# Quantised attention as one program of 24 units, and a token scan with its chunk-end passes moved into later sweeps

## The reference, cut to the two stages that change

The model embeds tokens and runs four layers of attention and feed-forward over 2 x 333 rows of 192. The change touches the attention of layer 0, a scan over tokens whose weights take a gradient step at every token, and that of layer 2, an integer attention.

## Time and profile before

| what | before |
|---|---|
| median of 3 runs (lowest to highest) | 2081.57 us (2081.52 to 2082.36) |
| the profiled execution: own time, span | 2083.92 us, 2082.1 us |
| busy: PE, DVE, ACT, POOL | 1445.4, 1267.7, 788.5, 486.7 us |
| sweeps of the scan (executions of the `z` line, L1117) | 336 |
| one sweep, from the start of `z` to the next: sweep 0 of a chunk; sweep 4 | 2.44 us (461.72 to 464.16); 2.27 us (471.41 to 473.68) |
| one unit of the attention, first exponential pass to the next | 9.21 us (1478.90 to 1488.11) |

### The profile page before, as it was taken

The page is one execution under the profiler, slowest core; times in us unless marked ns, Lnnn a source line. Parts: engine busy times, 40 slices in busy tenths (PEclk is TensorE's granted clock), DMA queues, the critical chain, the costliest instruction groups (busy, mean ns, idle before and its releaser), DMA issues. The chain is left out here.

```text
span 2082.1 us, 29433 instructions
## 1 busy us (share of the span) xinstructions
PE 1445.4 (69%) x7404; PEld 997.7 (48%) x7404; DVE 1267.7 (61%) x6154; ACT 788.5 (38%) x2507; POOL 486.7 (23%) x846
## 2 busy tenths in 40 slices
PE   4678888888888888844899559842212378455885
PEld 3355555555555555533566348732212368234563
DVE  3267777777777777756455341259879522566443
ACT  0234444444444444410222112158768311253452
POOL 6211121221222111200465200001011023100485
PEclk8689999999999999965899769965555579655897
DMA  4610000000000000042233500200000013700144
GB/s 89 148 65 2 2 2 2 2 2 2 2 2 2 2 2 2 2 125 56 36 48 47 125 0 23 69 0 1 0 0 0 1 51 100 200 1 11 32 56 63
DMA packets 64367, 71.58 MB, mean 34 GB/s; under 512 B 14173, under 2 KB 54091, under 8 KB 64037
## 3 DMA queue, kind: packets, MB, share of 16 engines
q1 hardware_dynamic: 47679, 52.11, 10.0%
q0 software_dynamic: 15424, 16.30, 5.3%
q10 hardware_dynamic: 1102, 1.35, 0.2%
HBM read 56.25 MB, written 13.48 MB: 33 GB/s over the span
## 5 line engine op out<-in xcount | busy, mean ns | idle before, releaser
L957 PE MATMUL ps<-idle 128*128 128x512 bf16 x1536 | 393.1, 383 | 1.6 <-PEq L67 1.6
L929 POOL TENSOR_TENSOR ttt_pz<-ttt_z,g_row 126x64 f32<-126x64 f32 x336 | 119.1, 354 | 630.2 <-DVE ttt_z L1117 623.3
L1012 ACT ACTIVATE ttt_junk_a<-ttt_z 126x65 f32<-126x65 f32 x336 | 87.0, 259 | 431.5 <-DVE ttt_z L1117 431.5
L997 PE MATMUL ps<-ttt_q,ttt_lhs 126*126 126x65 f32 x672 | 143.2, 295 | 103.3 <-ACT ttt_lhs L1019 80.2
L957 PEld LDWEIGHTS ps<-idle 128*128 128x128 bf16 x1536 | 155.3, 110 | 108.0 <-issue 6.8
L997 PEld LDWEIGHTS ps<-ttt_q,ttt_lhs 126*126 126x126 f32 x672 | 100.5, 188 | 183.8 <-ACT ttt_lhs L1019 183.0
L1117 DVE SCALAR_TENSOR_TENSOR ttt_z<-ps,z 126x64 f32<-126x64 f32 x336 | 97.7, 291 | 139.9 <-PE ps L999 139.9
L999 PE MATMUL ps<-ttt_zw,ttt_lhs 126*126 126x65 f32 x672 | 146.6, 300 | 0.3
L1019 ACT ACTIVATE ttt_lhs<-inner,ttt_r 126x126 f32<-126x126 f32 x320 | 128.1, 400 | 5.2 <-DVE ttt_r L1046 0.2
L2464 PE MATMUL ps<-qa_vb,qa_pt 111*111 111x16 bf16 x216 | 24.2, 243 | 147.4 <-ACT qa_pt L2534 147.4
L999 PEld LDWEIGHTS ps<-ttt_zw,ttt_lhs 126*126 126x126 f32 x672 | 100.4, 189 | 32.7 <-DVE ttt_zw L1057 0.5
(11 more groups left out here) (623 smaller groups left out, 3534.5 us busy)
## 6 DMA issues: line engine op xcount, KB each, us to landing
swiglu_w<-in_L_ffn_mlp_w_dram SPq DMA_DIRECT2D x16, 576.0 KB
w<-in_L_ffn_W_dram SPq DMA_DIRECT2D x8, 768.0 KB
swiglu_w<-in_L_ffn_mlp_w_dram SPq DMA_DIRECT2D x2, 2304.0 KB
w<-in_L_ffn_W_dram SPq DMA_DIRECT2D x8, 576.0 KB
gn_w<-in_L_ffn_fc_w_dram SPq DMA_DIRECT2D x16, 288.0 KB, 9.0
gn_w<-in_L_ffn_fc_w_dram SPq DMA_DIRECT2D x1, 4608.0 KB, 26.4
w<-in_L_ffn_W_dram SPq DMA_DIRECT2D x8, 384.0 KB
ttt_rows<-outr SPq DMA_DIRECT2D x102, 5.2 KB
```

The costliest lines, as they stand in the source:

```text
L929: G.tensor_tensor(pz[:, 0:HD], z, g2_row[:, :], ALU.mult).then_inc(pz_ready, 1)
L957: mm(k.ps[:, 1, :], k.idle[:, 0:128], k.idle[:, :], start=True, stop=True)
L997: mm(z_bank, lhs[:, :], q_[:, :], start=True, stop=False)
L1012: nc.scalar.activation(junk_a[:, :], zs[:, 0:HD + 1], ACT.Square, scale=HD ** -0.5, accum_out=v[:, :]).then_inc(v_ready, 1)
```

```diff
@@ scan, POOL
-                        if i < 3:
-                            if i == 0 and c:
-                                pool.wait_ge(ge_ready, c)
-                                pool.wait_ge(state_mm, 2 * c)
-                            js = slice(2 * i, 2 * i + 2)
-                            G.tensor_tensor(eg[:, js, :], ge[:, :].unsqueeze(1).broadcast_to([RJ, 2, HD]),
-                                            member[:, js].unsqueeze(2).broadcast_to([RJ, 2, HD]), ALU.mult).then_inc(spread, 1)
-                        elif i < 6:
+                        if 3 <= i < 6:
@@ scan, PE
-                        if i == 0:
+                        if i == 1:
                             if c:
                                 pe.wait_ge(gd_ready, c)
                             mm(zq_b[0:RJ, 0:HD], inner_q[n][:, :], gd[:, :], start=False, stop=True).then_inc(zq_ready, 1)
                         elif i in (4, 5):
                             half = i - 4
-                            pe.wait_ge(spread, 3 * (c + 1))
+                            pe.wait_ge(spread, NJ * c + 3 * (half + 1))
@@ scan, ACT
-                        if i == 11:
+                        if i == 0:
+                            nc.scalar.copy(z0[p][:, :], z).then_inc(z0_ready, 1)
+                        elif i in (2, 3):
+                            if i == 2 and c:
+                                act.wait_ge(ge_ready, c)
+                                act.wait_ge(state_mm, 2 * c)
+                            for j in range(3 * (i - 2), 3 * (i - 1)):
+                                nc.scalar.activation(eg[:, j, :], ge[:, :], ACT.Copy, scale=member[:, j:j + 1]).then_inc(spread, 1)
+                        elif i == 11:
...
-                        elif i == 3:
+                        elif i == 1:
                             if c:
                                 act.wait_ge(zq_base, NJ * c)
@@ scan, DVE
-                        V.reciprocal(r2[:, :], v[:, :]).then_inc(r2_ready, 1)
+                        V.reciprocal(r2[m % 2][:, :], v[:, :]).then_inc(r2_ready, 1)
...
-                        V.tensor_scalar(zw[:, :], zs[:, 1:HD + 2], w[:, :], r2[:, :], ALU.mult, ALU.mult).then_inc(zw_ready, 1)
+                        V.scalar_tensor_tensor(zw[:, :], zs[:, 1:HD + 2], w[:, :], r2[m % 2][:, :].broadcast_to([RJ, HD + 1]), ALU.mult, ALU.mult
+                                               ).then_inc(zw_ready, 1)
                         if i == 0:
-                            step(V.tensor_copy(z0[p][:, :], z))
+                            if c:
+                                dve.wait_ge(zq_ready, c)
+                                step.wait()
+                                V.tensor_scalar(gd[:, :], gh[:, 0:HD], gh[:, HD:HD + 1], r2[1 - m % 2][:, :], ALU.add, ALU.mult).then_inc(gd_ready, 1)
+                            dve.wait_ge(z0_ready, c + 1)
                         elif i == 1:
+                            if c:
+                                dve.wait_ge(spread, NJ * c)
+                                dve.wait_ge(gd_ready, c)
+                                V.tensor_scalar(ge[:, :], gd[:, :], eta[n], None, ALU.mult).then_inc(ge_ready, 1)
+                        elif i == 2:
                             dve.wait_ge(zq_ready, c + 1)
-                            step(V.bn_stats(st6[:, :], zq_b[0:RJ, 0:HD]))
-                        elif i == 2:
-                            step(V.bn_aggr(mv[:, :], st6[:, :]))
+                            step.start(V.bn_stats(st6[:, :], zq_b[0:RJ, 0:HD]))
                         elif i == 3:
+                            step.wait()
+                            step.start(V.bn_aggr(mv[:, :], st6[:, :]))
+                        elif i == 4:
+                            step.wait()
                             V.tensor_scalar(mv[:, 1:2], mv[:, 1:2], TTT_EPS, None, ALU.add).then_inc(zq_var, 1)
...
                         elif i == C - 1:
-                            dve.wait_ge(zq_ready, c + 1)
-                            dve.wait_ge(spread, 3 * (c + 1))
+                            if c:
+                                dve.wait_ge(gd_ready, c)
                             dve.wait_ge(q_ready, m + 1)
                             dve.wait_ge(zw_ready, m + 1)
-                            step(V.tensor_tensor(gh[:, :], q_[:, :], zw[:, :], ALU.add))
-                            V.tensor_scalar(gd[:, :], gh[:, 0:HD], gh[:, HD:HD + 1], r2[:, :], ALU.add, ALU.mult).then_inc(gd_ready, 1)
-                            dve.wait_ge(gd_ready, c + 1)
-                            V.tensor_scalar(ge[:, :], gd[:, :], eta[p], None, ALU.mult).then_inc(ge_ready, 1)
+                            step.start(V.tensor_tensor(gh[:, :], q_[:, :], zw[:, :], ALU.add))
                             dve.wait_ge(base_out, c + 1)
@@ quantised attention
-        def batch(first_tile, b):
-            units = [(u, nt, g) for u, (nt, g) in enumerate((nt, g) for nt in range(TPB) for g in range(NHG))]
+        units = [(u, nt, g) for u, (nt, g) in enumerate((nt, g) for nt in range(NT) for g in range(NHG))]
...
-                    for w in range(2):
-                        V.tensor_copy(qk_b[:, w, :, :], qk_t[:, w, bass.ds(b, 1), :, :].rearrange("p o g s -> p (o g) s")).then_inc(picked, 1)
-                    V.tensor_copy(v_b[:, :, :], v_q[:, bass.ds(first_tile, TPB), :]).then_inc(picked, 1)
...
                     if v >= 2:
                         weights(v - 2)
-                    if v + 1 < U:
-                        shift(v + 1)
                     if v < U:
                         remainder(v)
+                    if v + 1 < U:
+                        shift(v + 1)
...
-        with nc.Fori(0, B) as b:
-            batch(b * TPB, b)
```

More of the change, by code:

```diff
@@ L701, in ttt_attention @@
         std = k.sb("ttt_std", [RJ, 1], F32, c)
-        r2 = k.sb("ttt_r2", [RJ, 1], F32, c)
+        r2 = [k.sb(f"ttt_r2_{n}", [RJ, 1], F32, c) for n in range(2)]
         zsum, a1, a2, w = (k.sb("ttt_" + n, [RJ, 1], F32, c) for n in ("zsum", "a1", "a2", "w"))
@@ L906, in chunks @@
             with stage(nc, "mm_ready", "z_ready", "v_ready", "std_ready", "r2_ready", "pz_ready", "mean_ready", "lhs_ready", "q_ready", "dve_done", "zw_ready",
-                       "gd_ready", "ge_ready", "picked", "spread", "zq_ready", "zq_var", "zq_rstd", "out_ready", "stored", "state_mm", "state_ready",
+                       "gd_ready", "ge_ready", "z0_ready", "picked", "spread", "zq_ready", "zq_var", "zq_rstd", "out_ready", "stored", "state_mm", "state_ready",
                        "k_masked", "q_masked", "gram_ready", "rows_ready", "rows_out", "inner_ready", "base_mm", "base_out", "zq_base", "warmed") as \
                     (block, mm_ready, z_ready, v_ready, std_ready, r2_ready, pz_ready, mean_ready, lhs_ready, q_ready, dve_done, zw_ready,
-                     gd_ready, ge_ready, picked, spread, zq_ready, zq_var, zq_rstd, out_ready, stored, state_mm, state_ready,
+                     gd_ready, ge_ready, z0_ready, picked, spread, zq_ready, zq_var, zq_rstd, out_ready, stored, state_mm, state_ready,
                      k_masked, q_masked, gram_ready, rows_ready, rows_out, inner_ready, base_mm, base_out, zq_base, warmed):
@@ L1018, in _ @@
                         act.wait_ge(r2_ready, m + 1)
-                        nc.scalar.activation(lhs[:, :], (inner_x if i == C - 1 else inner[p])[:, :], ACT.Copy, scale=r2[:, :]).then_inc(lhs_ready, 1)
-                        if i == 11:
+                        nc.scalar.activation(lhs[:, :], (inner_x if i == C - 1 else inner[p])[:, :], ACT.Copy, scale=r2[m % 2][:, :]).then_inc(lhs_ready, 1)
+                        if i == 0:
[7 more added lines that the diff above has]
+                        elif i == 11:
                             act.wait_ge(rows_ready, c + 1)
@@ L1080, in _ @@
                             dve.wait_ge(zq_rstd, c + 1)
-                            step(V.tensor_scalar(y[:, :], zq_b[0:RJ, 0:HD], mv[:, 0:1], rq[:, 0:1], ALU.subtract, ALU.mult))
+                            step.start(V.tensor_scalar(y[:, :], zq_b[0:RJ, 0:HD], mv[:, 0:1], rq[:, 0:1], ALU.subtract, ALU.mult))
                         elif i == 8:
-                            step(V.tensor_tensor(y[:, :], y[:, :], g_row[:, :], ALU.mult))
+                            step.wait()
+                            step.start(V.tensor_tensor(y[:, :], y[:, :], g_row[:, :], ALU.mult))
                         elif i == 9:
-                            step(V.tensor_tensor(y[:, :], y[:, :], b_row[:, :], ALU.add))
+                            step.wait()
+                            step.start(V.tensor_tensor(y[:, :], y[:, :], b_row[:, :], ALU.add))
                         elif i == 10:
+                            step.wait()
                             if c:
@@ L1119, in _ @@
                         dve.wait_ge(z_ready, m + 1)
-                    dve.wait_ge(ge_ready, PASS)
+                    step.wait()
+                    dve.wait_ge(zq_ready, PASS)
```

(190 more changed lines are left out.)

180 lines of the change are left out of this document (removed).

## The result

The changed kernel takes 2017.93 us (median of 4 runs, 2014.08 to 2019.62) against 2081.97 us before (4 runs, 2081.52 to 2084.61); the ratio is 0.9687, 95% interval 0.967 to 0.9705.

The account below looks back on a forecast made before the run. Both stages were taken as bound by chains: the scan by one through ACT, DVE and PE, the attention by DVE's pace. Gains of 21 us and 29 us sum to 50 us, giving 2032 us, range 2018 to 2050.

Parts of the forecast that it names:

- the sum for the scan: Scan of layer 0: `zw` 9 us, `gd` 5 and POOL's spreading 7 together gain 21 us.
- the new order: Attention, DVE: `remainder` ahead of `shift` fills the 0.48 us wait for POOL's row floor, 10 us over some 21 units.
- the drain: Attention, units 10 to 12: 39.7 us pass where 20 to 22 would do; removing drain and refill is worth 18 us.
- `zw` as a three-operand pass: Scan, DVE: `zw` costs 283 ns like `q` instead of 316, 33 ns less in 336 sweeps; at most 11 us, taken as 9.
- `gd` leaves the path at the chunk's end: Scan, chunk's end: `gd` moved behind a later `zw` into DVE's idle time saves about 0.32 us, 5 us over 16 chunks.
- Without POOL's spreading: Scan: without POOL's gradient work, three sweeps of a chunk lose 0.13 to 0.17 us each, 7 us in all.
- ACT's new passes fit behind `lhs`: Scan, ACT: the added passes fit behind `lhs`, where ACT waits for `z` anyway; no cost was counted.
- the copies: Attention: the copies at the start give 1 us more.
- ACT's new order may close a cycle with DVE: Attention: square before `divide` and `scale_logits` stretches units to about 12 us, giving 2095 us; chance of slower 0.03.

## Why the forecast was right in direction and 14 us short

The main cause of the measured 64 us is that two chains became shorter, each by about half of it. In the scan, side work and waits left the chain from one `z` to the next: with the scan changed alone the kernel took 2051.68 us, 30.5 less than before (by its interval 27 to 34). In the attention, the drain and refill between the two batches went (20.2 us) and the new order of passes ended a wait in every unit (13.3 us): with both changed the kernel took 2017.93 us, 33.75 less again. The forecast named both chains and had 21 and 29 us for them.

The step that failed is in the sum for the scan: it priced the passes that move and put the waits that move with them at nothing, without a reason. They were worth 5.6 us. In the attention the mechanism was right, and two terms were too small: the new order (10 us, measured 13.3, some 2.8 of it in the first fill) and the drain (18 us, measured 20.2). Step by step, where a sweep is one turn of the scan's chain, 21 to each of 16 chunks:

- *`zw` as a three-operand pass: 33 ns less a sweep, at most 11 us, cut to 9 because the first matmul also holds PE.* The size is right, in part by luck. With `zw` put back to two per-partition scalars the kernel took 2026.90 us, 9 more than the changed kernel. The pass costs 316 ns in that form and 288 in the new one, so 28 ns came off and not 33; and all of it reached the sweep (2.24 instead of 2.21 us), so the first matmul hid none of it. Two errors cancel.
- *`gd` leaves the path at the chunk's end: 5 us.* Right in size. The last sweep of a chunk went from 2.64 to 2.28 us; less the 0.03 of `zw`, 0.33 x 16 = 5.3 us. `ge` left that place too, and no run put either back alone, so that it is `gd` by itself is not shown.
- *Without POOL's spreading three sweeps of a chunk lose 0.13 to 0.17 us: 7 us.* Right: 0.14 in sweep 0 and 0.15 in sweeps 1 and 2 are left once `zw` (0.03) and, in sweeps 1 and 2, a second wait (0.07) are taken off, 0.44 x 16 = 7.0 us, and DVE's dot product itself fell from 0.35 to 0.20 us in these three sweeps. With POOL put back for this work, in one pass of 126x192 in each of two other sweeps, those sweeps grew by 0.25 us, and the dot product from 0.20 to 0.46. The Trainium skill (GPSIMD Engine Reference, Key points) says that GpSimd shares its SBUF interfaces with VectorE and contends with instructions that have two SBUF inputs; the dot product has two, and the trace agrees, with 0.26 us more beside a pass of 0.50.
- *ACT's new passes fit behind `lhs`.* Right: sweep 2, which has three of them, takes 2.21 us like a plain sweep.
- *Left out of the scan: the second wait ahead of `z`.* This is the step that failed. Where DVE waited for the end of a chunk pass right behind it, that wait stood ahead of the one for PE, and the profile put the idle time down to PE alone. Sweeps 1, 2, 7, 8 and 9 lost such a wait, 0.07 us each, 0.35 x 16 = 5.6 us. With one more wait, met long before, put in front of `z` in three sweeps, and old ones put back in two, the five sweeps so changed went from 2.21 to 2.28 us.
- *Also left out: irregular sweeps.* In the profiled execution before, the sweeps that lie over 0.12 us above the usual time of their number add up to 4.8 us over that time, after to 2.0. Of this, 3.6 us before and 0.4 after are in sweeps that touch a stretch of lower granted clock; the rest is delays at full clock, as in sweep 7 after. Such a stretch lies near 506.5 us of the kernel before (stretch, its length, PE busy and count, granted clock, DMA; then DVE's next `z`):

```profile
496.00:506.50 10.50, 8.94 (x47) 0.94 0.01 2
506.50:509.00 2.50, 2.50 (x11) 0.56 0.00 0
```
```profile
508.96 0.29 DVE L1117 SCALAR_TENSOR_TENSOR ttt_z<-ps,z 126x64 f32<-126x64 f32 x1 [1.48 <-PE ps L999]
```

Near the lower of its two levels, 1.2 GHz instead of 2.4, `z` waited 1.48 us for PE in that sweep, where 0.5 is usual; the six idle matmuls ahead of it are those that this sweep has in every chunk. Whether the change keeps such stretches away is not settled: of the five variants, the one with two scalars in `zw` and the one with the added waits had them again, three did not. So 27 us of the scan's 30 are explained by the runs and the sweeps, and the 3 of irregular sweeps may be chance. The attention:

- *A unit of the attention loses 0.48 us of waiting for POOL: 10 us.* Too small. The time from the pass ahead of `shift` to the next fell by 0.56 us, since behind a wait a pass also loses the 0.08 us by which passes otherwise overlap, and the new order brings the first exponential pass 2.8 us earlier too. With the old order put back, on DVE and ACT together, the kernel took 2031.20 us, 13.3 more; POOL's row floor was waited for 0.47 us in a unit again.
- *The drain and refill between the batches are worth 18 us, the copies 1.* Slightly off: 20.2 and 0.6 us. With the old order kept, first to last unit took 233.92 us in the loop and 213.69 in one program. The two units and context passes that remain take 19.5 us at the old pace (10.30 and 9.20), below the 20 to 22 assumed. Besides draining, DVE sat 4.41 us at the loop's turn before, with no releaser in the profile; the straight program has no such gap:

```profile
1514.51 0.75 DVE L2607 COPY qa_qkb<-qa_qkt 128x999 bf16 x2 [4.41 <-issue]
```

The Trainium skill (Runtime: NRT & Kernel Launch, Instruction fetch mechanics) says that a taken branch out of the fetched stretch makes the engine wait for its instructions; no run here tells that from the barrier that stood in the same place.

- *On the other side: ACT's new order may close a cycle with DVE, units of 12 us, 2095 us.* It did not: a plain unit takes 8.64 us, ACT still waits 0.55 us in it for DVE's remainder, and DVE has no wait left there.

So the sum was short by 9 us in the scan, where the waits (5.6) and the irregular sweeps (3) were not counted, and by about 5 in the attention, where the wait was priced at the idle time that the profile names and the drain a little too low. The range's low end was set 14 us under the likeliest case and was missed by 0.07 us.

## What to carry to other kernels

Where a chain of short passes repeats hundreds of times, read the interval between the same two starts, sweep by sweep: what differs between sweeps with and without a side job is the cost of the job and its waits, even where the profile puts the idle time down to something else. Look at the single values behind a median as well: one sweep here had two. On the engine that sets the pace, a wait can cost more than the idle gap that the profile shows, here 0.56 us for a gap of 0.48. When work is moved behind a later wait, move its own waits away from the critical pass as well.

## What the runs showed of the hardware

- A second semaphore wait ahead of the DVE pass `z` delayed it by 0.06 to 0.07 us, even where it was met long before and the pass still waited about 0.5 us for another engine.
- A DVE pass over 126x65 fp32 with two per-partition scalars took 316 ns; with one of them as a broadcast second tensor 288.
- A POOL pass of 126x192 that ran beside a DVE dot product of 126x64 made it 0.46 us long instead of 0.20, one of 126x128 0.35, and in both cases the sweep paid about all of it.
